# Dealing the value matmuls of two token groups between the halves of three quantised weights

### Which function is being tuned?

```python
x = x + _L0_xattn_ref(_layernorm(x), ctx, ctx, ...)     # mLSTM heads over ctx
x = x + _L0_ffn_ref(_layernorm(x), ...)                 # 8 experts, 2 per token, 320 slots each
x = x + _L1_xattn_ref(_layernorm(x), ctx, ...)          # attention; its values are:
#   v = jnp.einsum('bsh,hd->bsd', value, Wv) + bv
x = x + _L1_ffn_ref(_layernorm(x), ...)                 # 3 blocks of two layers, weights:
#   w = (q / 7.5 - 1) * repeat(scale, 16)   plus a low-rank part  lb @ la
```

### What was edited?

The values of group 1, before in one piece ahead of `weight(3)`, are dealt one matmul at a time behind the chunks of weights 3 and 4. The values of group 2, before behind the last expert, are dealt behind the chunks of weight 5, with two left over behind it. The copies out of PSUM move with them on ScalarE, and the waits are set to match: the first expert's `hidden` now waits for the copies of three value groups.

```diff
 # ScalarE
                 if i == NB + 4:
                     w1_first(0)
-                    copy_vT(1)
             ffn_weight(3)
...
             ffn_weight(4)
+            copy_vT(1)
             ffn_weight(5)
+            copy_vT(2)
...
-            copy_vT(2)
             copy_vT(3)
 # TensorE
-            def attn_values(g):
+            def attn_values(g, parts=range(2 * DC)):
...
                 elif g == 2:
+                    pe.wait_ge(lb_copied, NL // 2)
+                else:
                     pe.wait_ge(relu_ready, E * FC)
-                for o in range(DC):
-                    for c in range(DC):
-                        ins = mm(bank[VT_BANK[g] + o][:, :], wv_sb[:, c, o * P:(o + 1) * P], ctxT[:, c, g * GT:(g + 1) * GT],
-                                 start=(c == 0), stop=(c == DC - 1))
-                ins.then_inc(vT_done, 1)
+                for part in parts:
+                    o, c = part // DC, part % DC
+                    ins = mm(bank[VT_BANK[g] + o][:, :], wv_sb[:, c, o * P:(o + 1) * P], ctxT[:, c, g * GT:(g + 1) * GT],
+                             start=(c == 0), stop=(c == DC - 1))
+                    if part == 2 * DC - 1:
+                        ins.then_inc(vT_done, 1)
...
-            def weight(l):
+            def weight(l, chunks=range(DC)):
...
-                if i == NB + 4:
-                    attn_values(1)
-            weight(3)
-            weight(4)
-            weight(5)
+            for k, l in enumerate((3, 4)):
+                for c in range(DC):
+                    weight(l, (c,))
+                    attn_values(1, (DC * k + c,))
+            for c in range(DC):
+                weight(5, (c,))
+                attn_values(2, (c,))
+            attn_values(2, (2, 3))
...
                     if first and f < 4:
                         pe.wait_ge(wT_lo_ready, NL)
-                        pe.wait_ge(lb_copied, NL // 2)
+                        pe.wait_ge(vT_copied, 3 * DC)
...
-            attn_values(2)
             attn_values(3)
```

More of the change, by code:

```diff
@@ L1672, in turn_lora @@
                 ins.then_inc(lb_turned, 1)
-            def attn_values(g):
-                if g == 0:
+            def attn_values(g, parts=range(2 * DC)):
+                if 0 not in parts:
+                    pass
+                elif g == 0:
                     pe.wait_ge(attnw_in, 32)
@@ L1681, in attn_values @@
                 elif g == 2:
+                    pe.wait_ge(lb_copied, NL // 2)
+                else:
                     pe.wait_ge(relu_ready, E * FC)
-                for o in range(DC):
-                    for c in range(DC):
-                        ins = mm(bank[VT_BANK[g] + o][:, :], wv_sb[:, c, o * P:(o + 1) * P], ctxT[:, c, g * GT:(g + 1) * GT],
-                                 start=(c == 0), stop=(c == DC - 1))
-                ins.then_inc(vT_done, 1)
-            def weight(l):
[L1691 to L1697, removed]
+                for part in parts:
[5 more added lines that the diff above has]
+            def weight(l, chunks=range(DC)):
+                if 0 in chunks:
+                    pe.wait_ge(wdeq_ready, l + 1)
+                    pe.wait_ge(lb_copied, l // 2 + 1)
+                    if l < 2:
+                        pe.wait_ge(exp_done, (2 * NB - 1 + l) * HU)
+                    else:
+                        pe.wait_ge(wT_lo_ready, l - 1)
+                for c in chunks:
                     at = c * D
@@ L1703, in weight @@
                                  ident[:, :], start=False, stop=(o == DC - 1), skip_group_check=True)
-                ins.then_inc(wT_done, 1)
+                if DC - 1 in chunks:
+                    ins.then_inc(wT_done, 1)
             max_rows(0)
```

### Where does the old version spend its time?

The page is one execution under the profiler, slowest core; times in us unless marked ns, Lnnn a source line. Parts: engine busy times, 40 slices in busy tenths (PEclk is TensorE's granted clock), DMA queues, the critical chain, the costliest instruction groups (busy, mean ns, idle before and its releaser), DMA issues.

```text
span 466.9 us, 8927 instructions
## 1 busy us (share of the span) xinstructions
PE 416.1 (89%) x2681; PEld 349.7 (75%) x2681; DVE 352.3 (75%) x1171; ACT 276.0 (59%) x682; POOL 183.9 (39%) x195
## 2 busy tenths in 40 slices
PE   1867999999989899999999999858888879989994
PEld 0634777777755699999999999457766778879773
DVE  5728989999774385586577577168998889989985
ACT  1748988888534365457447444216666378688670
POOL 5303244777787000000000000388885376566620
PEclk9987999999998599999999999959999999999999
DMA  9997000111000424734644520122100000000014
GB/s 260 243 366 253 1 1 2 51 54 48 31 20 27 149 90 148 236 99 153 225 131 165 176 93 29 59 81 61 36 19 2 1 0 3 1 0 0 1 41 141
DMA packets 34431, 40.79 MB, mean 87 GB/s; under 512 B 7630, under 2 KB 30182, under 8 KB 34264
## 3 DMA queue, kind: packets, MB, share of 16 engines
q1 hardware_dynamic: 29064, 32.41, 21.7%
q0 software_dynamic: 3728, 7.86, 5.1%
q10 hardware_dynamic: 1600, 0.05, 0.2%
HBM read 31.93 MB, written 11.53 MB: 93 GB/s over the span
## 4 chain that ended last, share of the span: by engine, by line
PE 57%; DVE 12%; issue 12%; POOL 10%; ACT 5%; DMA 3%; DVEq 1%; SPq 0%; POOLq 0%; ACTq 0%
PE bank L1608 6%; PE bank L1522 6%; POOL gath L499 6%; PE bank L1623 5%; PE bank L1788 5%; PE bank L1789 5%; PE bank L1790 5%; PE bank L1771 4%; PE bank L1772 4%; PE bank L1773 4%; PE bank L1596 3%; DVE yb L1406 2%; DVE xnT L1442 2%; POOL rstd L516 2%; PE bank L1593 2%
## 5 line engine op out<-in xcount | busy, mean ns | idle before, releaser
L499 POOL DMA_INDIRECT gath<-experts_dram,dest x32 | 34.2, 1067 | 155.2 <-DMA experts_dram<-y_sb 147.2
L1788 PE MATMUL bank<-w_hi,h_hi 128*128 128x256 f32 (+1 forms) x192 | 54.9, 286 | 0.0
L1789 PE MATMUL bank<-w_lo,h_hi 128*128 128x256 f32 (+1 forms) x192 | 53.8, 280 | 0.0
L1790 PE MATMUL bank<-w_hi,h_lo 128*128 128x256 f32 (+1 forms) x192 | 53.8, 280 | 0.0
L1623 PEld LDWEIGHTS bank<-v_aug,scratch 128*128 128x128 f32 x256 | 33.4, 191 | 14.4 <-issue 10.8
L741 ACT CAST w_hi<-w_raw 128x1024 fp32r<-128x1024 f32 x16 | 16.7, 1044 | 42.8 <-PE bank L1790 42.8
L1771 PE MATMUL bank<-xT_hi,w_hi 128*128 128x320 f32 x128 | 40.8, 319 | 1.1 <-issue 1.1
L749 ACT ACTIVATE h_ring<-bank,b_cur 128x320 f32<-128x320 f32 x64 | 33.0, 527 | 13.1 <-PE bank L1773 13.0
L1772 PE MATMUL bank<-xT_lo,w_hi 128*128 128x320 f32 x128 | 40.6, 317 | 0.0
L1773 PE MATMUL bank<-xT_hi,w_lo 128*128 128x320 f32 x128 | 40.5, 317 | 0.0
L510 POOL TENSOR_TENSOR hg_lo<-xnT,hg_hi 128x512 fp32r<-128x512 f32 x24 | 31.0, 1295 | 23.5 <-ACT hg_hi L780 23.5
(11 more groups left out here) (221 smaller groups left out, 1292.2 us busy)
## 6 DMA issues: line engine op xcount, KB each, us to landing
w_raw<-in_L_ffn_w SPq DMA_DIRECT2D x16, 1024.0 KB, 5.5
slots_dram<-zero_row POOLq DMA_DIRECT2D x1, 2560.0 KB, 14.9
xres<-in_x SPq DMA_DIRECT2D x4, 512.0 KB, 7.6
ctx_tok<-in_ctx SPq DMA_DIRECT2D x4, 512.0 KB, 8.4
xin<-slots_dram SPq DMA_DIRECT2D x8, 256.0 KB, 4.9
experts_dram<-y_sb SPq DMA_DIRECT2D x8, 256.0 KB, 2.6
wraw<-in_L_ffn_qweights SPq DMA_DIRECT2D x6, 256.0 KB, 10.7
out_x<-o_sb SPq DMA_DIRECT2D x3, 512.0 KB, 2.9
```

Source lines behind the costliest of these rows:

```text
L499: pool.indirect_dma_start(out=gath[:, b % 4, k, :], out_offset=None, in_=experts_dram[:, :], in_offset=bass.IndirectOffsetOnAxis(ap=dest[: ...
L1788: mm(dst, h_hi[:, f, ms], w2_hi[:, f, :], start=(f == 0), stop=False)
L1789: mm(dst, h_hi[:, f, ms], w2_lo[:, f, :], start=False, stop=False)
L1790: ins = mm(dst, h_lo[:, f, ms], w2_hi[:, f, :], start=False, stop=(f == FC - 1))
```

### How fast was the old version?

| | |
|---|---|
| median of three runs | 468.85 us (468.8 to 469.95) |
| profiled execution: its time, its span | 468.67 us, 466.9 us |
| busy share of the span | PE 89%, DVE 75%, ACT 59%, POOL 39% |
| granted TensorE clock, 142 to 146 us | 1.00 |
| the same, 146 to 148 us / 148 to 164 us | 0.88 / 0.50 |
| the same, 166 to 178 us | 1.00 |
| the same, 302 to 304 us / 306 to 314 us | 1.00 / 0.50 |

### Faster or slower?

New time over old: 1.0185, so slower.

The changed kernel took 476.94 us (median of four runs, 475.91 to 480.87) beside 468.83 us for the kernel before (four runs, 468.32 to 469.95): a ratio of 1.0185, interval 1.0123 to 1.0247. Measured again side by side, twelve runs of the changed kernel had a median of 476.50 us (469.29 to 480.82) and 29 runs of the kernel before one of 473.72 (468.43 to 478.87). So the changed kernel repeats, and the kernel before does not: of the 8.1 us on record, 2.8 (median) or 2.2 (mean; resampling the runs gives 0.1 to 4.1) are left when both run side by side. Of 64 later runs of the kernel before, 11 were under 470 us. If runs were drawn independently, four of four that low would have, as an estimate, a chance of one in a thousand, so why the first four all were is not known.

A forecast was written before the change was run, and what follows sets the result against it. Ahead of the experts the rows of `xin`, then TensorE, were taken to set the pace. +0.5 for the later hidden layer, -2.7 for its clock, some tenths taken back by VectorE's splits: -1.9, so 467.0 us, range 465.6 to 470.2.

The forecast's parts named there:

- The dealt 512-column matmuls would hold the clock: Weights 3 to 5 ahead of the experts: full clock through the weights, likeliest through the short turn of the slots too.
- The clock of the one trace stands for the kernel: Before the change: clock fell during weights 3 to 5, so the hidden layer ran at 0.50 from 159.16 to about 164.6.
- If the clock falls in the deal the time is about 474.5 us: Fall about halfway through the deal: remaining 7 us take near 13, slots turned some 6 us later; any slowdown given 0.20.
- The price of the deal at full clock, 14.7 us: Weights 3 to 5 with dealt values: 6 x 1.27 + 8 x 0.89 = 14.7 us, from near 142.25 to 156.95.
- Group 2's copy on ScalarE delays the slots' rounding by about half a microsecond: Ahead of the experts: ScalarE copies group 2 (1.3 us) before rounding the slots; hidden layer starts near 159.65, 0.5 us later.
- The hidden layer at full clock gives back 2.7 us: First expert's hidden layer: 5.4 us at half clock for work worth 2.7 at full clock, so 2.7 us comes back.
- Behind the experts nothing is won: Behind the experts: TensorE already idles 5.85 us for VectorE, which waits for the gather; removing 3.5 us only lengthens that.
- The rival: Experiments' theory B: group 2's 3.5 us of work ahead of the slots is the whole cost; no chance given.

### Why was the prediction wrong?

The forecast was a gain of 1.9 us, and the first comparison gave a loss of 8.1 (476.9 against 468.8 us). Two things make up this loss. About 5 to 6 us are the kernel before, whose first four runs stood at the low end of what it does later. The other 2 to 3 us are the change, and their main cause is this: the change took away a solid block of eight 512-column matmul records (3.5 us of group 1's values) that had filled TensorE's wait for the routing mask, and what it put in its place, chunks of small weight matmuls with two value records behind each, ran at half clock. In the profiled run this dealt stretch took 20.5 us, with the clock at 0.50 in its first 12.6; the same stretch at full clock took 14.55. That the missing block, and not the added work, is the main cause was shown by putting the block back as pure extra work: with 3.5 us more for TensorE the kernel became 4.0 us faster (1.5 to 6.4; median 471.7 against 476.5 us side by side), and the granted clock, averaged over twelve runs of each, rose from 0.951 to 0.967.

Point by point:

- *The dealt 512-column matmuls would hold the clock.* This is the step that failed. The forecast had the deal run at 1.00 from 142.25 to 156.95 us. It ran from 145.85 to 166.31. It started 3.6 us late, mainly because the clock had already fallen twice ahead of it (near 127.7 and 141.4) and the router's matmuls, from which the mask is made, started 2.9 us later than before (142.93 against 140.05); and it took 5.8 us longer, for the half clock. In the four traces of kernels without the block the clock is down from a point between 139 and 143 us; in the four with it, it holds from 126 to at least 146.
- *The clock of the one trace stands for the kernel.* Also wrong, and not seen at all. The forecast took the kernel before for one with a steady 468.8 us, whose clock falls because weights 3 to 5 run without value matmuls between them. In 64 later runs it had a median of 473.7 us and ranged from 467.9 to 478.9, and the time went with the run's mean granted clock: 0.958 to 0.969 in the eight shortest runs, 0.943 to 0.949 in the eight longest. In a second trace of it the same weights ran at 1.00 to their end at 153.60, so the fall that the change was to prevent does not come there in every run. The four runs of the changed kernel were typical of it (476.9, then 476.5). Side by side the change costs 2.2 us in the mean (0.1 to 4.1).
- *If the clock falls in the deal the time is about 474.5 us.* This way to a loss was named, and it is the one that came, 2.4 us under the measured 476.9. It had the fall halfway into the deal; the fall came ahead of it. That the number comes so near is in part luck: it stands 6 us above a kernel before of 468.8, and side by side the loss was 2 to 3 us.
- *The price of the deal at full clock, 14.7 us.* Right: 14.55 in the run with the block added.
- *Group 2's copy on ScalarE delays the slots' rounding by about half a microsecond.* Right: TensorE waited 1.65 us for the rounded slots instead of 1.09, and the copy of 1.0 us stands on the chain of waits.
- *The hidden layer at full clock gives back 2.7 us.* Nearly right: from its start to that of the second layer took 8.2 us instead of 10.65, so 2.5 came back. In the profiled run of the kernel with both the block and the deal, where the clock held all the way, the later turn of the slots takes this away again: its second layer starts at 170.43 us, against 169.81 before.
- *Behind the experts nothing is won.* Right: TensorE's idle time there grew from 5.85 to 9.24 us, and from the second layer to the end all eight traces take 297 to 299 us.

The rival, that group 2's work ahead of the slots is the whole cost, fell in two more experiments: with group 2 taken back behind the experts the kernel stayed 1.9 us above the kernel before (0.3 to 3.5), and with group 2 dealt but group 1 solid it was no slower than it (1.3 us below, from 3.0 below to 0.4 above). So group 2's work ahead of the slots cost nothing clear with the block, nor without it (2.2 us above the kernel before with it, 1.9 without it).

What stays open: what makes the clock fall near 128 or 140 us. The same TensorE instructions stand ahead of that point in all eight traces, and the fall precedes the place of the block in time, so the block can't be said to have averted it in a given run. Four traces against four may be in part the draw; the clock averaged over all runs does not rest on them. It could be that the block brings a fallen clock back sooner: in the changed kernel the clock was back near 134.6, 1.1 us into the earlier block of group 0, where the deal took 12.6 us; this is argued and was not tried. Beside the kernel before, the changed kernel's mean granted clock is only 0.002 lower (0.951 against 0.954). As an estimate, that is 0.002 of the span, about 1 us. So it is shown that the missing block costs time, but not how the 2.2 us of the changed kernel are shared between the clock and the 3.5 us of work that now stands ahead of the slots. Whether the idle time for the mask alone would cost the clock was not settled: with the rank matmuls moved so that nothing waits, the kernel took 472.7 us (470.4 to 477.9).

### What carries over to other kernels?

A solid run of wide matmuls in a wait may be doing a second job, keeping TensorE's clock: before breaking it up and dealing it out, ask what the loose stretch costs at half clock, and whether that stretch then becomes the last to arrive. Read the granted clock in more than one trace before taking any duration as the kernel's own, and compare variants side by side in ten runs or more: four runs of each put 8.1 us on a change that costs about 2. A variant that adds work and gets faster, with a higher granted clock over all its runs, is strong evidence that the clock and not the work was the cost.

### What did the runs show of the hardware?

The clock fell while TensorE, as the profile shows it, was busy all the time: 2.00 of 2.00 us in every window from 118 to 128 us in the changed kernel, and from 142 to 148 in the kernel before:

```profile
146.00:148.00 2.00, 2.00 (x11) 1.50 (x10) 0.58 (x1) 0.70 (x2) 1.39 (x3) 0.88 0.06 18
```

So no idle time stood right ahead of these falls. In the deal, chunks of small matmuls with two value records behind each, the clock then stayed at 0.50 for 12.6 us without a gap. The same stretch ran at 1.00 for all its 14.55 us in another run, so such work does not always bring the clock down. It also fell at waits ahead of the slots: 0.6 us behind one of 1.67 us, and at the end of one of 3.95. And it fell at different places in runs of one and the same kernel, near 147.5 us in one trace of the kernel before and near 157.5 in the other.

The Trainium skill says, in "TensorE: Matmul & The Clock Gate", Part 1: The HAM clock gate, that the gate's timing does not start afresh when a kernel starts, so that the point at which the clock rises varies from run to run, there by half a microsecond either way. That the point of a change differs between runs of one kernel these two traces show as well, for the fall, but by 10 us; that the gate's timing is what makes it differ, no run here shows.
